# Whole-bank stores between attention and projection, with one expert tile fewer and another order of the expert steps

## The diff under test

The self attention of the first layer stores its bank of 128 rows in one transfer to a tensor `banks` of twice the rows. The projection of that layer reads sums and values from it by strided access, with four loads a tile. In the expert phases the number of tiles is 2T/128 + experts - 1 (39 and 47), where it was 2T/128 + experts (40 and 48). GpSimd's small add on `spare` ahead of each gather is gone and GpSimd's steps are unrolled. ScalarE begins a step with the first half of the split and copies y one step later; VectorE begins with its first half too.

```diff
-        N_STORES = 8
+        N_STORES = 1
...
-                    for h in range(4):
-                        pool.dma_start(rows_of(t, attnT, h * HD, HD), o_sb[p][32 * h:32 * h + HD, :]).then_inc(stored[p], 16)
-                        total = sums[bass.ds(t // KVH, 1), bass.ds(t % KVH * 4 + h, 1), :].rearrange("b r t -> (b r) t")
-                        pool.dma_start(total, o_sb[p][32 * h + HD:32 * h + HD + 1, :]).then_inc(stored[p], 16)
+                    pool.dma_start(banks_out[bass.ds(t // KVH, 1), bass.ds(t % KVH * P, P), :].rearrange("b r t -> (b r) t"), o_sb[p][:, :]).then_inc(stored[p], 16)
...
+    N_RAW = KD if bank_rows else 1
...
+                             attnT.rearrange("b (h r) t -> (b h) r t", r=bank_rows)[:, D // H, :]).then_inc(sums_in, 16)
...
+                    if bank_rows:
+                        heads = attnT.rearrange("b (h r) t -> b h r t", r=bank_rows)[bass.ds(t // NTB, 1), :, 0:D // H, bass.ds(t % NTB * P, P)]
+                        for c in range(KD):
+                            sp.dma_start(raw[p][:, c, :], heads[:, c * H // KD:(c + 1) * H // KD].rearrange("b h r t -> (b h) r t")).then_inc(at_loaded[p], 16)
...
-    U, UC, NTL, NE = m.units, m.chunks, m.tiles, m.routed
+    U, UC, NE = m.units, m.chunks, m.routed
+    NTL = 2 * T // P + NE - 1
+    HALF = m.tiles // 2
...
-                return st.item(stage) // 2 + st.slot(stage, 2) * (NTL // 2)
+                return st.item(stage) // 2 + st.slot(stage, 2) * HALF
...
# expert phase, GpSimd
-                    pool.wait_ge(spare_step, t + 1)
-
-                    pool.tensor_tensor(spare[:, 1:2], spare[:, 0:1], spare[:, 0:1], ALU.add).then_inc(spare_step, 1)
                     pool.indirect_dma_start(x[p][:, :], None, xn_dram, bass.IndirectOffsetOnAxis(ap=idx[p][:, 0:1], axis=0)).then_inc(gathered[p], 16)
...
-            pipeline(pool, NTL, DEPTH, step, 4)
+            unrolled(pool, NTL, DEPTH, step, 4)
...
# expert phase, ScalarE: the first lines of a step
+                if st.live(3):
+                    ...
+                    split_half(0, up_hi[p], up_raw[p])
+                if st.live(6):
+                    t, p = st.item(6), st.slot(6, 2)
+                    act.wait_ge(down_ready, t + 1)
+                    ...
+                    act.activation(y[p][:, :], y_ps[p][:, :], ACT.Copy).then_inc(y_ready, 1)
                 if st.live(5):
                     ...
                     act.activation(hT_hi[p][:, :, :], h_ps[:, :, :], ACT.Copy).then_inc(hT_hi_ready, 1)
...
# its last lines
-                if st.live(5):
-                    t, p = st.item(5), st.slot(5, 2)
-                    act.wait_ge(down_ready, t + 1)
-                    ...
-                    act.activation(y[p][:, :], y_ps[p][:, :], ACT.Copy).then_inc(y_ready, 1)
...
# expert phase, VectorE
+                if st.live(3):
+                    ...
+                    split_half(0, t, up_lo[p], up_raw[p], up_hi[p])
                 if st.live(5):
                     ...
                     dve.tensor_tensor(hT_lo[p][:, :, :], h_ps[:, :, :], hT_hi[p][:, :, :].bitcast(F32), ALU.subtract).then_inc(hT_lo_ready, 1)
-                if st.live(3):
-                    ...
-                    split_half(0, t, up_lo[p], up_raw[p], up_hi[p])
```

More of the change, by code:

```diff
@@ L822, in head_rows, with paired_attention_phase @@
     return place
-def paired_attention_phase(nc, name, qT, kT, v_dram, attnT, sums, ident_dram, side_job):
+def paired_attention_phase(nc, name, qT, kT, v_dram, banks_out, ident_dram, side_job):
     ph = Phase(nc, name)
@@ L877, in paired_attention_phase @@
         N_LOADS = 6
-        N_STORES = 8
+        N_STORES = 1
         PV_AT = {4: (3, 0), 6: (3, 1), 0: (4, 2), 2: (4, 3)}
         COPY_AT = 3
-        def rows_of(t, src, first, n):
-            return src[bass.ds(t // KVH, 1), bass.ds(t % KVH * 4 * HD + first, n), :].rearrange("b r t -> (b r) t")
         @block.sync
@@ L1593, in context_split, with out_proj_phase @@
     return prepare
-def out_proj_phase(nc, name, attnT, w_T, x_in, x_out, exact, rms, xn_out=None, sums=None, inverses=None, spread_dram=None):
+def out_proj_phase(nc, name, attnT, w_T, x_in, x_out, exact, rms, xn_out=None, sums=None, inverses=None, spread_dram=None, bank_rows=0):
     ph = Phase(nc, name)
@@ L1670, in _ @@
             if H:
-                sp.dma_start(sums_sb[:, :], sums.rearrange("b h t -> (b h) t")).then_inc(sums_in, 16)
+                sp.dma_start(sums_sb[:, :], sums.rearrange("b h t -> (b h) t") if not bank_rows else
+                             attnT.rearrange("b (h r) t -> (b h) r t", r=bank_rows)[:, D // H, :]).then_inc(sums_in, 16)
             sp.dma_start(w_raw[:, :, :], w_T).then_inc(w_in, 16)
@@ L1689, in step @@
                                 sp.wait_ge(squares_ready, t - NS + 1)
-                    src = attnT.rearrange("b (c p) t -> p b c t", p=P)[:, bass.ds(t // NTB, 1), :, bass.ds(t % NTB * P, P)]
-                    sp.dma_start((raw if H else at)[p][:, :, :].rearrange("p c (b t) -> p b c t", b=1), src).then_inc(at_loaded[p], 16)
+                    if bank_rows:
+                        heads = attnT.rearrange("b (h r) t -> b h r t", r=bank_rows)[bass.ds(t // NTB, 1), :, 0:D // H, bass.ds(t % NTB * P, P)]
+                        for c in range(KD):
+                            sp.dma_start(raw[p][:, c, :], heads[:, c * H // KD:(c + 1) * H // KD].rearrange("b h r t -> (b h) r t")).then_inc(at_loaded[p], 16)
+                    else:
+                        src = attnT.rearrange("b (c p) t -> p b c t", p=P)[:, bass.ds(t // NTB, 1), :, bass.ds(t % NTB * P, P)]
+                        sp.dma_start((raw if H else at)[p][:, :, :].rearrange("p c (b t) -> p b c t", b=1), src).then_inc(at_loaded[p], 16)
                     if st.reused(0):
@@ L1802, in step @@
                     t, p, f = st.item(0), st.slot(0), st.slot(0, 2)
-                    dve.wait_ge(at_loaded[p], 16 * st.uses(0))
+                    dve.wait_ge(at_loaded[p], 16 * N_RAW * st.uses(0))
                     if st.reused(0):
@@ L2771, in expert_phase @@
         ident = sb("ident", [P, P])
-        plan = sb("plan", [1, NTL, 2], I32)
+        plan = sb("plan", [1, m.tiles, 2], I32)
         idx = [sb(f"idx{p}", [P, 1], I32) for p in range(4)]
@@ L2787, in expert_phase @@
         y = [sb(f"y{p}", [P, D]) for p in range(2)]
-        spare = sb("spare", [P, 2])
         x_ps = ps("x_ps", [P, KD, P])
@@ L2796, in expert_phase @@
         pads_set = sem("pads_set")
-        spare_step = sem("spare_step")
         idx_in = [sem(f"idx_in{p}") for p in range(4)]
@@ L2860, in _ @@
             for p in range(2):
-                sp.wait_ge(stored[p], 16 * (NTL // 2))
+                sp.wait_ge(stored[p], 16 * ((NTL + 1 - p) // 2))
         @block.gpsimd
         def _(pool):
-            pool.memset(spare[:, :], 0.0).then_inc(spare_step, 1)
-            pool.wait_ge(spare_step, 1)
             def step(st):
@@ L2892, in step @@
             def step(st):
+                if st.live(3):
+                    t, p = st.item(3), st.slot(3, 2)
+                    act.wait_ge(up_in[p], 16 * st.uses(3, 2))
+                    if st.reused(3, 2):
+                        act.wait_ge(up_ready, t - 1)
+                    split_half(0, up_hi[p], up_raw[p])
+                if st.live(6):
+                    t, p = st.item(6), st.slot(6, 2)
+                    act.wait_ge(down_ready, t + 1)
+                    if st.reused(6, 2):
+                        act.wait_ge(stored[p], 16 * (st.uses(6, 2) - 1))
+                    act.activation(y[p][:, :], y_ps[p][:, :], ACT.Copy).then_inc(y_ready, 1)
                 if st.live(5):
@@ L2923, in step @@
                     act.activation(dn_hi[p][:, :, :], dn_raw[p][:, :, :], ACT.Copy).then_inc(dn_hi_ready, 1)
-                if st.live(5):
-                    t, p = st.item(5), st.slot(5, 2)
-                    act.wait_ge(down_ready, t + 1)
-                    if st.reused(5, 2):
-                        act.wait_ge(stored[p], 16 * (st.uses(5, 2) - 1))
-                    act.activation(y[p][:, :], y_ps[p][:, :], ACT.Copy).then_inc(y_ready, 1)
             pipeline(act, NTL, DEPTH, step, 4)
@@ L2996, in step @@
             def step(st):
+                if st.live(3):
+                    t, p = st.item(3), st.slot(3, 2)
+                    if st.reused(3, 2):
+                        dve.wait_ge(up_ready, t - 1)
+                    split_half(0, t, up_lo[p], up_raw[p], up_hi[p])
                 if st.live(5):
@@ L3326, in mixture @@
     x_early = scratch("x_early", [EARLY * P, D])
-    y = scratch("y", [m.slots, D])
+    y = scratch("y", [m.slots - P, D])
     token_of_slot = scratch("token_of_slot", [m.slots, 1], I32)
@@ L3352, in decoder @@
     attnT = scratch("attnT", [B, D, S])
+    banks = scratch("banks", [B, 2 * D, S])
     sums, inverses = [scratch(kind, [B, 32, S]) for kind in ("sums", "inverses")]
@@ L3361, in decoder @@
```

(6 more changed lines are left out.)

## The computation

```python
x = x + _L0_attn_ref(_layernorm(x), Wq, Wk, Wv, Wo)
x = x + _L0_xattn_ref(_layernorm(x), ctx, ctx, gamma)
x = x + _L0_ffn_ref(_layernorm(x), ...)      # 8 experts of 352 units, 2 per token, 2 shared
x = x + _L1_attn_ref(_layernorm(x), w_qkv, w_proj, q_gain)
x = x + _L1_xattn_ref(_layernorm(x), ctx, mask)
x = x + _L1_ffn_ref(_layernorm(x), ...)      # 16 experts of 256 units, 2 per token, 1 shared
# _L0_attn_ref: 32 heads of 16, 8 key heads
scores = einsum('bkgqd,bkld->bkgql', qg, k) * SCALE
out = einsum('bkgql,bkld->bkgqd', softmax(scores), v)   # then @ Wo.T
# routed experts: (silu(h @ gate.T) * (h @ up.T)) @ down.T, weighted and added
```

## Baseline

| | before |
|---|---|
| median of three runs | 2746.02 us (2740.64 to 2747.05) |
| the profiled execution, its time | 2739.86 us |
| its span in the trace | 2738.3 us |
| TensorE matmul busy | 2212.9 us (81%) |
| VectorE busy | 1751.6 us (64%) |
| ScalarE busy | 1226.8 us (45%) |
| GpSimd busy | 1206.9 us (44%) |
| mean granted TensorE clock | 0.904 |

### Profiler output for the unedited kernel

How to read it: one execution, slowest core, us unless ns; L and a number is a source line. 1 busy time by engine, 2 the same in 40 slices (tenths; PEclk the granted TensorE clock), 3 DMA queues, 4 the chain that set the end, 5 groups by cost and what they waited for, 6 DMA issues and landing times. The chain is left out here.

```text
span 2738.3 us, 41536 instructions
## 1 busy us (share of the span) xinstructions
PE 2212.9 (81%) x12096; PEld 1566.9 (57%) x12096; DVE 1751.6 (64%) x3169; ACT 1226.8 (45%) x1730; POOL 1206.9 (44%) x1152
## 2 busy tenths in 40 slices
PE   6678999956899649699997946699794959599979
PEld 5523333335556327588886935355373736488878
DVE  6458888826566474288885759566336665377755
ACT  2326777732433212288783224255431212388851
POOL 1235433332234346199994102122236134488862
PEclk9859999978899869899998979599897979799999
DMA  5552222137677352334335433444245142466555
GB/s 167 172 195 95 66 65 63 56 96 247 167 175 181 95 199 30 107 131 157 118 100 181 167 138 95 115 110 109 80 166 184 56 174 45 130 204 196 184 172 187
DMA packets 262184, 368.02 MB, mean 134 GB/s; under 512 B 61624, under 2 KB 142808, under 8 KB 258216
## 3 DMA queue, kind: packets, MB, share of 16 engines
q1 hardware_dynamic: 184232, 263.03, 30.8%
q0 software_dynamic: 35584, 82.46, 10.2%
q10 hardware_dynamic: 42240, 20.98, 2.6%
HBM read 365.03 MB, written 118.17 MB: 176 GB/s over the span
## 5 line engine op out<-in xcount | busy, mean ns | idle before, releaser
L1058 DVE TENSOR_REDUCE attn_neg_max<-attn_s_ps 128x1 f32<-128x512 f32 x512 | 323.0, 684 | 85.9 <-PE attn_s_ps L1002 85.7
L965 ACT ACTIVATE attn_probs<-attn_st_ps 128x1024 f32<-128x1024 f32 x256 | 254.4, 1024 | 147.4 <-PE attn_st_ps L983 146.3
L1002 PE MATMUL attn_s_ps<-attn_k_st,attn_q_st 48*128 48x512 f32 x512 | 207.1, 485 | 55.0 <-DMA attn_k_st<-kT_parts 33.7
L1002 PEld LDWEIGHTS attn_s_ps<-attn_k_st,attn_q_st 48*128 48x128 f32 x512 | 91.7, 198 | 223.7 <-DVE attn_neg_max L1058 175.4
L2994 DVE TENSOR_TENSOR ffn0experts_up_lo<-ffn0experts_up_raw,ffn0experts_up_hi 128x1408 fp32r<-128x1408 f32 x80 | 189.7, 2372 | 40.9 <-ACT ffn0experts_up_hi L2890 40.9
L2883 POOL TENSOR_TENSOR ffn0experts_dn_lo<-ffn0experts_dn_raw,ffn0experts_dn_hi 128x1536 fp32r<-128x1536 f32 x40 | 186.8, 4670 | 19.2 <-ACT ffn0experts_dn_hi L2923 17.3
L2994 DVE TENSOR_TENSOR ffn1experts_up_lo<-ffn1experts_up_raw,ffn1experts_up_hi 128x1024 fp32r<-128x1024 f32 x96 | 143.1, 1491 | 48.4 <-ACT ffn1experts_up_hi L2890 48.4
L1545 DVE CUSTOM_DVE_ANT_0 attn_masked<-attn_s_ps,attn_mask 128x512 f32<-128x512 f32 (+3 forms) x256 | 120.9, 490 | 80.4 <-PE attn_s_ps L1483 78.2
L432 POOL TENSOR_TENSOR qkv_q_cos<-qkv_qkv,qkv_cos 128x640 f32<-128x640 f32 x32 | 53.9, 1686 | 246.5 <-ACT qkv_qkv L378 246.5
L983 PE MATMUL attn_st_ps<-attn_q_st,attn_k_st 50*128 50x512 f32 x512 | 160.3, 458 | 2.1 <-DMA attn_q_st<-attn_max_lo 1.1
L2883 POOL TENSOR_TENSOR ffn1experts_dn_lo<-ffn1experts_dn_raw,ffn1experts_dn_hi 128x1024 fp32r<-128x1024 f32 x48 | 136.9, 2851 | 37.5 <-ACT ffn1experts_dn_hi L2923 37.5
(11 more groups left out here) (578 smaller groups left out, 6895.2 us busy)
## 6 DMA issues: line engine op xcount, KB each, us to landing
ffn0experts_up_raw<-in_w_up SPq DMA_DIRECT2D x40, 1408.0 KB
ffn1experts_up_raw<-in_w_up SPq DMA_DIRECT2D x48, 1024.0 KB
ffn0experts_dn_raw<-in_w_down SPq DMA_DIRECT2D x40, 768.0 KB
ffn1experts_dn_raw<-in_w_down SPq DMA_DIRECT2D x48, 512.0 KB
qT_parts<-qkv_qT_hi ACTq DMA_DIRECT2D x48, 256.0 KB
attn_q_st<-qT_parts SPq DMA_DIRECT2D x128, 96.0 KB
attn_q_st<-qT_parts SPq DMA_DIRECT2D x48, 256.0 KB, 3.7
ffn_y<-ffn1experts_y SPq DMA_DIRECT2D x48, 256.0 KB, 3.1
```

The lines of the kernel that those rows point to most:

```text
L965: act.activation(probs[g][:, :, :], st_ps[g % 2][:, :, :], ACT.Exp, scale=scale).then_inc(exp_ready, 1)
L1002: pe.matmul(s1_ps[BANK[g]][:, :], q_st[p][half, hp, qt * P:(qt + 1) * P], k_st[p][half, :], start=True, stop=True).then_inc(s1_ready, 1)
L1058: dve.tensor_reduce(neg_max[p % 2][:, col:col + 1], s1_ps[BANK[g]][:, :], AX.X, ALU.max, negate=True).then_inc(s1_read, 1)
```

## On the chip

Change in run time: +3.9%.

The changed kernel takes 2849.81 us (median of 4 runs, 2849.11 to 2851.22) where the kernel before took 2743.33 us beside it. The ratio is 1.0391, with a 95% interval of 1.0369 to 1.0412: slower by 106 us, where 32 us faster was forecast.

What follows compares the result with a forecast made beforehand. The prediction took TensorE's own work as the floor of the expert phases. Its terms, -12.8 - 18 - 3.3 + 2 = -32 us, gave 2714 us, with 2701 to 2732 us as the range.

Steps and rivals of the forecast that it cites:

- One tile less in each mixture: Expert phases: TensorE loses one tile of 7.31 us and one of 5.45 us, 12.8 us off the end.
- The new order within a tile: Expert phases: split first and copy later remove most waiting, 10 us in the first mixture and 8 in the second.
- TensorE's own work as the floor: Expert tiles: with the waits mostly gone, TensorE's work bounds; its wait of 14.7 us in 240 is 0.45 us a tile.
- ScalarE's 25.3 us of idle time in 240: Expert phases: ScalarE waits for the down product before its output copy, with the next weights' split queued behind.
- 7 us off a gain: First mixture: VectorE and GpSimd still disturb each other, so 10 of some 17 us are taken.
- The removed small add: Expert phases: GpSimd, busy nearly all of this phase, loses an add of 1577 ns each.
- The store, -3.3 us: End of the attention: of 3.8 us of issues showing after the last unit, seven of eight go, 3.3 us.
- the projection, +2 us: Projection: four loads a tile instead of one, 0.44 us each on SyncE, which has room; 2 us charged for its start.
- The way to a slower time: Expert phases: gathers and GpSimd's earlier subtractions hold VectorE back longer, giving about 2773 us; chance of slower 0.03.
- an even 0.5 us a tile: Expert phases, slower case: VectorE held back 0.5 us longer over 86 tiles, 43 us.
- 3% on a slower kernel: Whole kernel: chance 0.03 of slower, beside 0.92 for faster by over 0.3% and 0.05 for within 0.3%.
- The gathers: Expert phases, slower case: no longer preceded by the small add, they might hold VectorE back longer in each tile.

## Looking back

### Why the prediction was wrong

The main cause of the outcome is VectorE's new order in the expert phases: the first half of the split of the up weights stands ahead of hT_lo, the low part of the hidden values. Put alone into the kernel before, this edit takes 2868.07 us, 4.5% more; taken alone out of the changed kernel, it leaves 2733.09 us, where the changed kernel has 2849.81.

How it works, as far as runs show it. VectorE's halves of the up weights' split and GpSimd's subtraction for the down weights can't run at the same time: a half takes 1.61 us alone and up to 4.92 us behind GpSimd's 3.47 us. In the old order the short subtraction hT_lo, which takes one input from PSUM and isn't held (0.56 us), ran beside GpSimd. In the new one hT_lo, VectorE's low part of the tokens (xT_lo) and the hidden values h all queue behind a half that waits for GpSimd, so the second half is ready 0.2 us after GpSimd's next subtraction instead of 0.3 us before (1308.25 against 1308.57 us in the kernel before). In 19 of the first mixture's 39 tiles it then lasts 4.7 us and ends 3.1 us late. TensorE's gate product waits 2.90 us for it and comes back at a granted clock of half: its matmuls take 0.50 us for 0.32. Tiles of the first mixture are 10.13 us apart, not 7.31, and its 39 tiles take 99.6 us more than 40 did. A wait that makes GpSimd let the second half go first, with the new order otherwise kept, brings the time to 2752.55 us, the tiles to 7.47 us and the clock of the stretch from 1200 to 1440 us from 0.84 back to 1.00. That it is the lost race is thus shown. That the clock makes up nearly half of its price is read from traces and wasn't tested by itself: TensorE is busy for 8.24 us of a tile's 10.13 after the change and for 6.86 of 7.31 before it, with as many matmuls, so slower matmuls are about 1.4 of the 2.8 us more. A single pair of tiles agrees: second halves begin at 1303.57, 1311.45 and 1324.03 us, a tile of 7.9 and one of 12.6 us, the long one 5.3 over 7.31, of which 2.9 are the wait and about 2.4 are left for slower matmuls.

The second mixture lost less, 5.71 us a tile for 5.45. This loss too comes with VectorE's order (5.70 us a tile with this edit alone in the kernel before), but no second half is held there, and its mechanism stays open.

Step by step:

- One tile less in each mixture, 12.8 us. Right in kind and near in size: with both old orders back and the rest of the change kept, the stretches from the first to the last output are 7.5 and 7.6 us shorter than before, and the kernel takes 2732.26 us.
- The new order within a tile, a gain of 18 us: "With the split first and the copy a step later, most of that goes", with TensorE's own work as the floor. This is the step that failed, in sign and size: the new order of ScalarE and VectorE cost about 118 us (2849.81 against 2732.26 with both put back). ScalarE's 25.3 us of idle time in 240, which the prediction took for the thing to remove, was slack: with ScalarE's new order and VectorE's old one the tiles are (1447.1 - 1169.9)/38 = 7.29 us apart, where they were 7.31. As the trace before reads, the floor was a closed chain of VectorE and GpSimd: GpSimd's subtraction does its work from 1309.86, when the second half ends, for 3.4 us; then the first half runs for 1.4 to the start of xT_lo, xT_lo and h take 1.0, the second half 1.6, and the next turn begins at 1317.28: 7.42 us, the period in that stretch. No run took this chain apart. The prediction has no term for it: behind the mean of VectorE's split, 2372 ns, stood first halves of about 3.2 us and second halves of 1.61, and the wait for GpSimd was in the busy time. That the two disturb each other was said, and priced as 7 us off a gain.
- The removed small add, 1577 ns each, as relief for GpSimd. Wrong: the add lasted so long because it waited for VectorE (one that begins at 1305.78 us ends at 1307.35, where VectorE's half ends at 1307.30; the shortest took 188 ns). With it put back into the changed kernel the time is 2851.67 us in a single execution, so no relief is to be seen.
- The store, -3.3 us, and the projection, +2 us. Near enough as a sum: the part alone measures 1.0004 (0.9983 to 1.0026). Both terms were too small: after the last bank's copy the projection begins 8.0 us earlier (5.9 us after it for 13.9), not 3.3, and the four load issues of a tile cost 0.63 us each, not 0.44. With them SyncE's issues fill 4.5 of the 4.8 us of a tile (615.07 to 619.83), and the projection's outputs are 5.24 us apart for 4.61, 9.5 us in all. The remainder of the two is smaller than what single executions differ by without any edit in these phases.
- The way to a slower time. The prediction named GpSimd holding VectorE back, which is what happened, but as an even 0.5 us a tile and 2773 us, where the first mixture's tiles became 2.82 us longer and the second's 0.26. It had no term for a race that flips, nor for TensorE's clock, and it put 3% on a slower kernel. The gathers, which it named beside, are held (2.17 us for 0.97) in the kernel with both orders back too, and that one takes 2732.26 us.

The sum as measured: +99.6 us and +6.5 us in the two mixtures, with the tile less already in them, and nothing clear of the noise for the store and the projection; against the 106 us measured.

### What to carry to other kernels

When one instruction shows two durations in a timeline, look for the engine that it takes turns with, and draw that chain before calling an idle wait elsewhere the thing to remove. Put the short work that needs no turn between the long operations that do; an order that puts it behind a held one can flip who comes first in the next tile, and then the price is a step, not a slope. A margin of 0.3 us, as in the kernel before, is a thing to protect with an explicit wait or a better order before anything near it is moved. Here the better order was worth more than the wait: 2733.09 us with VectorE's old order, 2752.55 with the wait.

### What the runs showed of the hardware

GpSimd's issue of the gather takes 0.96 to 1.00 us in all 40 and 48 tiles of the kernel before, and 2.17 us in 35 of the 39 tiles of the changed one's first mixture, where it begins just after a VectorE split has begun to do its work (1308.69 us, with VectorE's half running from about 1308.5 to 1310.0). So the issue of an indirect transfer on GpSimd is held by a VectorE subtraction with both inputs in SBUF, not only GpSimd's arithmetic. In the kernel before, the small add took that wait itself, 1.57 us for one column, and the gather behind it 0.97.

A wait of 2.90 us of TensorE between busy stretches was followed by matmuls at the lower of its two levels, 1.2 GHz (granted clock 0.50), for the whole gate product and the start of the next one (from 1316.22 to about 1322 us), while the waits of about 0.5 us a tile in the kernel before left the granted clock at 1.00.

A DMA issue on SyncE is not one price: the loads of one tile cost 0.44 us in one transfer and 2.54 us as four, 0.63 us each, for the same 256 KB.
